# Cross attention with a capacity router: sigmoid for the softmax, centred router columns, new order on VectorE, fallback units across experts

## The edit

In the routing, the exponential of a logit difference is taken as s/(1-s) with s a sigmoid on ScalarE and the rest on VectorE, in place of the power on GpSimd. The router's columns are centred (their mean over the input width is taken off), so that the raw rows give the logits without the mean: two narrow products of transposed x (now sent along with the context) add to the output projection's columns, and the separate product, its eviction and its add are dropped. The groups become 6, 6, 6, 6 and 8 sequences instead of 8, 8, 8, 6 and 2. On VectorE an iteration now starts with the residual and the lower part of the weighted context, ahead of ranking and weight splits. Weight splits of expert 0 and the fallback stand two to an iteration; those of expert 1 move to the first expert unit. The ring of context tiles has four slots instead of five. Ten loads of constants become four. In the expert stage the first two fallback units have buffers of their own and are interleaved: their gate and up products come before the last down product of the expert ahead, their down product inside the next expert's first unit. The last scatters are waited for on SyncE.

```diff
-CX = 3 * H + 2 * C + 2
+CX = 3 * H + 2 * C + 2 + 2 * S
-XS, CS, HR = 8, 5, 16
-GROUPS = ((0, 8), (8, 8), (16, 8), (24, 6), (30, 2))
+XS, CS, HR = 8, 4, 18
+GROUPS = ((0, 6), (6, 6), (12, 6), (18, 6), (24, 8))
+SPLIT_AT = {4: (("F", 0), ("F", 1)), 5: (("F", 2), ("F", 3)), 6: (("F", 4), ("E", 0)), 7: (("E", 1), ("E", 2)),
+            8: (("E", 3), ("E", 4)), 14: (("E", 5),)}
...
-                if b >= 1 and b + 4 < B:
-                    sp.wait_ge(s["av_ps"], b)
-                    load_cx(b + 4)
+                if b >= 1 and b + 3 < B:
+                    sp.wait_ge(s["o_ps"], b)
+                    load_cx(b + 3)
...
-                gp.tensor_tensor(ex[:, j % 2, 0:g, :].rearrange("p g e -> p (g e)"), euler[:, 0:g * E],
-                                 expo[:, 0:g, :].rearrange("p g e -> p (g e)"), ALU.pow).then_inc(s["ex_ok"], 1)
+                sc.activation(sg[:, 0:g, :], expo[:, 0:g, :], ACT.Sigmoid).then_inc(s["ex_ok"], 1)
+                own.link(v.tensor_scalar(om[:, 0, 0:g, :], sg[:, 0:g, :], -1.0, 1.0, ALU.mult, ALU.add))
+                own.link(v.reciprocal(om[:, 1, 0:g, :], om[:, 0, 0:g, :]))
+                own.link(v.tensor_tensor(exj, sg[:, 0:g, :], om[:, 1, 0:g, :], ALU.mult))
...
-            act_e.dma_start(wk_sb[:], wkT.rearrange("(k p) d -> p k d", p=128)).then_inc(s["proj_in"], 16)
-            act_e.dma_start(wq_sb[:], wqT.rearrange("(k p) d -> p k d", p=128)).then_inc(s["proj_in"], 16)
+            act_e.dma_start(small_sb[:], small).then_inc(s["proj_in"], 16)
...
-            def router_y(t):
-                until(pe, s["yw_ok"], t)
-                for h in range(2):
-                    last = mm(ps_y[0:S, 0:E], yT[:, h, :], wr_sb[:, h, :], h == 0, h == 1)
-                last.then_inc(s["yw_ps"], 1)
             def output(b):
                 pe.wait_ge(s["av_ok"], b + 1)
...
+                for h in range(2):
+                    mm(ps_o[0:S, H:HX], xT_of(b)[:, h, :], wrc[:, h, :], False, False)
...
             for b in range(B):
...
                 if b >= 1:
-                    own.wait()
                     add_x(b - 1)
                     stats2(b - 1)
...
+                lower_av(b)
...
+                if b in PART_AT:
+                    part, j = PART_AT[b]
+                    parts[part](j)
...
-                if 8 <= b < 14:
-                    split_lo(0, b - 8)
-                if 17 <= b < 23:
-                    split_lo(1, b - 17)
-                lower_av(b)
...
-                    unit(lo, cut, k, None if no_previous(k) else (k - 1) % 2)
+                    unit(lo, cut, k, None if no_previous(k) else (k - 1) % 2, cut if k - 1 in FBLOCKS else None, single_before(k))
...
+                elif k + 1 < len(FBLOCKS):
+                    pe.wait_ge(s["f_split"], 5)
+                    pe.wait_ge(s["gT_ok"], pe.snap(lo + k + 1))
+                    gate_up_fallback()
+                    down(lo, FBLOCKS[k] % 2, 3)
+                    next_hT(pe.snap(lo + k + 1))
+                    cut = k + 1
                 else:
...
-                    for i in range(2):
-                        pe.wait_ge(yo_ok[i], lo)
-                    with pe.Fori(cut, end) as f:
-                        unit_fallback(f, lo)
+                    with pe.Fori(k, end) as f:
+                        g1 = pe.snap(f + lo + 1)
+                        pe.wait_ge(s["gT_ok"], g1)
+                        gate_up_fallback()
+                        next_hT(g1)
+                        for i in range(2):
+                            pe.wait_ge(fyo_ok[i], f)
+                        down_fallback(pe.snap(f + 1), lo)
                     cut = end
-                    cut1 = pe.snap(cut + 1)
-                    for i in range(2):
-                        pe.wait_ge(fyo_ok[i], cut1)
-                    settle(pe, s["settled"])
```

More of the change, by code:

```diff
@@ L39, with group_of, raw_of, raw_count @@
 LN_EPS, RMS_EPS = 1e-5, 1e-6
[L42 to L48, removed]
+INNER = len(GROUPS) - 1
+LAST = [b0 + g - 1 for b0, g in GROUPS]
+PART_AT = {LAST[j] + 4 + i: (p, j) for j in range(INNER) for i, p in enumerate(("A", "N", "B", "C", "D"))}
+RANK1_AT = {LAST[j] + 6: j for j in range(INNER)}
+RANK2_AT = {LAST[j] + 7: j for j in range(INNER)}
+EXP_AT = {LAST[j] + 6: j for j in range(INNER)}
+ROWS_AT = {LAST[j] + 9 + i: (GROUPS[j][0] + i,) for j in range(INNER - 1) for i in range(GROUPS[j][1])}
+LATE = GROUPS[INNER - 1][0]
+SPLIT_AT = {4: (("F", 0), ("F", 1)), 5: (("F", 2), ("F", 3)), 6: (("F", 4), ("E", 0)), 7: (("E", 1), ("E", 2)),
+            8: (("E", 3), ("E", 4)), 14: (("E", 5),)}
+def group_of(t):
+    return [j for j, (b0, g) in enumerate(GROUPS) if b0 <= t < b0 + g][0]
+def raw_of(e):
+    return 0 if e == 0 else (e + 1) % 2
+def raw_count(e):
+    return 64 * (1 + len([k for k in range(e) if raw_of(k) == raw_of(e)]))
 class Chain:
@@ L81, in until, with build @@
         engine.wait_ge(sem, n)
-def build(nc, x, cx, g2, bvc, wqT, bq, wkT, bk, wvT, wvn, bv, wr, norms, wg, wu, wd, fwg, fwu, fwd, pad, out):
+def build(nc, x, cx, small, wvT, wvn, bv, norms, wg, wu, wd, fwg, fwu, fwd, pad, out):
     stack = ExitStack()
@@ L163, in build @@
         expo = sb("expo", [S, GM, E])
-        ex = sb("ex", [S, 2, GM, E])
+        sg = sb("sg", [S, GM, E])
+        om = sb("om", [S, 2, GM, E])
+        ex = sb("ex", [S, GM, E])
         pm = sb("pm", [S, GM, 2, E])
@@ L253, in no_previous, with single_before @@
             return e == 0 or (e - 1) in FBLOCKS
-        def f_before(e):
-            return sum(1 for b in FBLOCKS if b < e)
+        def single_before(e):
+            return FBLOCKS.index(e - 1) if e - 1 in FBLOCKS[:-1] else None
         block = stack.enter_context(nc.Block())
@@ L324, in _ @@
                     load_x(b + 6)
-                for t in BASE_AT.get(b - 1, ()):
+                for t in ROWS_AT.get(b - 1, ()):
                     store_base(t)
-            for t in range(16, B):
+            for t in ROWS_AT.get(B - 1, ()) + tuple(range(LATE, B)):
                 store_base(t)
@@ L334, in fill @@
                 at = sp.value_load(tot_i[0:1, e:e + 1], min_val=0, max_val=CAP if e < E else N)
-                sp.dma_start(payload[bass.ds(at + PITCH * e, PADS), :], pad[:]).then_inc(tail_in[e], 16)
+                rows = PADS if e < E else FPADS
+                sp.dma_start(payload[bass.ds(at + PITCH * e, rows), :], pad[0:rows]).then_inc(tail_in[e], 16)
             def cumulated(k):
@@ L373, in _ @@
                 else:
-                    end = sp.value_load(fend_i[0:1, k:k + 1], min_val=k + 1, max_val=N // UNIT)
                     units_before = cumulated(FBLOCKS[k] + 1)
                     sp.wait_ge(tail_in[E], 16)
[L377 to L382, removed]
+                    if k + 1 < len(FBLOCKS):
+                        load_unit(sp.snap(units_before + k), FBASE + k * UNIT)
+                        cut = k + 1
+                    else:
+                        end = sp.value_load(fend_i[0:1, 0:1], min_val=k + 1, max_val=N // UNIT)
+                        with sp.Fori(k, end) as f:
+                            load_unit(sp.snap(f + units_before), sp.snap(f * UNIT + FBASE))
+                        cut = end
+            units = cumulated(E)
+            load_unit(sp.snap(units + cut), FBASE)
             for p in range(2):
@@ L385, in _ @@
             sp.wait_ge(s["fill_out"], 16)
+            for i in range(2):
+                all_added, all_fadded = sp.snap(units * 16), sp.snap(cut * 16)
+                sp.wait_ge(added[i], all_added)
+                settle(sp, s["settled"])
+                sp.wait_ge(fadded[i], all_fadded)
+                settle(sp, s["settled"])
         @block.gpsimd
@@ L400, in _ @@
             own.put(gp.iota(dump_i[:], [[S, B]], DUMP, 1))
-            own.put(gp.memset(euler[:], float(np.e)))
+            own.put(gp.memset(x_sb[:, :, H:HX], 0.0))
             own.put(gp.memset(hrow[:, :, H:PAY], 0.0))
@@ L445, in _ @@
                     power2(b - 3)
-                sum_z(b)
                 if b % 2 == 1 and b + 3 < B:
                     power1(b + 3)
[L449 to L452, removed]
+                sum_z(b)
+                for t in ROWS_AT.get(b, ()):
                     scatter_rows(t)
                 own.restart()
[L455 to L464, removed]
+            scatter_rows(LATE)
+            power2(30)
+            for t in range(LATE + 1, B):
                 scatter_rows(t)
@@ L700, in _ @@
                     hi = act_e.value_load(cum_i[0:1, k + 1:k + 2], min_val=2 * k + 2, max_val=MAXU)
-                    unit(lo, cut, k + 1 if 1 <= k < E - 1 else None)
+                    unit(lo, cut, k + 1 if k < E - 1 else None)
                     with act_e.Fori(act_e.snap(lo + 1), hi) as u:
@@ L705, in _ @@
                 else:
-                    end = act_e.value_load(fend_i[0:1, k:k + 1], min_val=k + 1, max_val=N // UNIT)
-                    with act_e.Fori(cut, end) as f:
-                        unit_fallback(f, lo)
```

(133 more changed lines are left out.)

372 lines of the change are left out of this document (142 added, 230 removed).

## The program it belongs to

```python
# attention: sigmoid weights, no softmax over keys
qp = layernorm(x) @ Wq.T + bq;  kp = ctx @ Wk.T + bk;  vp = ctx @ Wv.T + bv
x = x + tanh(g_xattn) * (sigmoid(qp @ kp.T / 8) @ vp)
# feed-forward on h = layernorm(x), N = 3584 tokens, E = 8 experts, capacity 1024
probs = softmax(h @ Wr);  w_topk, e_topk = top_k(probs, 2)
pos = running count of tokens per expert;  keep = pos < 1024
expert(e, t) = gelu(rms(t)*norm_w[e] @ Wg[e]) * (rms(t)*norm_w[e] @ Wu[e]) @ Wd[e] + t
combined = h + sum_k w_topk[k] * expert(e_topk[k], h) * keep[k]
fallback = gelu(rms(h)*f_norm @ fWg) * (rms(h)*f_norm @ fWu) @ fWd + h
x = x + tanh(g_ffn) * where(any dropped, fallback, combined)
```

## Baseline

| what | value |
|---|---|
| time, median of 3 runs | 565.69 us |
| time of the profiled execution | 562.7 us |
| span of the profiled execution | 561.0 us |
| TensorE matmul busy | 437.9 us, 78% |
| VectorE, ScalarE, GpSimd busy | 293.8, 250.0, 265.9 us |
| mean granted TensorE clock | 0.895 of full speed |
| HBM traffic | 56.07 MB read, 24.35 MB written |

### One profiled run, no edit

How to read it: one execution, slowest core, us unless ns; L and a number is a source line. 1 busy time by engine, 2 the same in 40 slices (tenths; PEclk the granted TensorE clock), 3 DMA queues, 4 the chain that set the end, 5 groups by cost and what they waited for, 6 DMA issues and landing times.

```text
span 561.0 us, 10820 instructions
## 1 busy us (share of the span) xinstructions
PE 437.9 (78%) x3364; PEld 404.0 (72%) x3364; DVE 293.8 (52%) x973; ACT 250.0 (45%) x594; POOL 265.9 (47%) x300
## 2 busy tenths in 40 slices
PE   2499989898789985000599769999969999699990
PEld 1478877786668764000599669999959999699990
DVE  2134577867477547312155636557537485465550
ACT  2066666677467635110134415445416463254330
POOL 3024237577967977886023322434442443524342
PEclk9999999999899967555599968999969999989995
DMA  7458454587489224235175632734645625424341
GB/s 256 167 161 276 158 179 129 185 311 210 138 261 305 88 70 150 62 113 183 40 216 115 171 59 40 199 71 77 194 76 118 151 46 113 66 52 56 61 77 19
DMA packets 41790, 75.95 MB, mean 135 GB/s; under 512 B 7045, under 2 KB 27266, under 8 KB 41602
## 3 DMA queue, kind: packets, MB, share of 16 engines
q1 hardware_dynamic: 28256, 59.15, 32.4%
q0 software_dynamic: 11424, 15.41, 16.1%
q10 hardware_dynamic: 2066, 0.86, 0.6%
HBM read 56.07 MB, written 24.35 MB: 143 GB/s over the span
## 4 chain that ended last, share of the span: by engine, by line
PE 55%; POOL 12%; issue 11%; DMA 9%; DVE 5%; ACT 3%; ACTq 1%; DVEq 1%; SPq 1%; POOLq 1%
PE bank L1060 52%; POOL payload L437 5%; POOL ex L428 4%; DMA out<-yo,sidx_now 4%; DMA bv_sb<-bv 3%; PE bank L1181 2%; DMA hg<-payload 1%; PE bank L1072 1%; DVE yo L993 1%; POOL zs L422 1%; POOL out L487 1%; POOL rs L416 1%; DMA payload<-hrow,slot_i 0%; DVE avT L754 0%; POOL zs L423 0%
## 5 line engine op out<-in xcount | busy, mean ns | idle before, releaser
L1060 PE MATMUL bank<-hgT,wg_sb 128*128 128x256 f32 x624 | 94.5, 289 | 8.2 <-DVE yo_fb L1035 4.3
L1060 PE MATMUL bank<-hgT,wu_sb 128*128 128x256 f32 x624 | 92.5, 286 | 0.0
L487 POOL DMA_INDIRECT out<-yo,sidx_now x52 | 81.4, 1565 | 22.5 <-POOL sidx_now L481 13.5
L1060 PEld LDWEIGHTS bank<-hgT,wg_sb 128*128 128x128 f32 x624 | 84.5, 198 | 9.5 <-issue 9.3
L1060 PE MATMUL bank<-wd_sb,act 128*128 128x256 f32 x624 | 85.3, 287 | 0.0
L1060 PEld LDWEIGHTS bank<-hgT,wu_sb 128*128 128x128 f32 x624 | 83.1, 195 | 0.0
L674 ACT ACTIVATE gel<-bank 128x256 f32<-128x256 f32 x104 | 39.9, 384 | 94.7 <-PE bank L1060 89.7
L1060 PEld LDWEIGHTS bank<-wd_sb,act 128*128 128x128 f32 x624 | 78.6, 193 | 0.2 <-DVE act L1005 0.2
L1001 DVE TENSOR_TENSOR bank<-gel,bank 128x256 f32<-128x256 f32 x104 | 44.4, 427 | 60.2 <-ACT gel L674 54.9
L437 POOL DMA_INDIRECT payload<-hrow,slot_i x64 | 61.2, 956 | 18.7 <-issue 17.2
L481 POOL COPY sidx_now<-ring 128x2 int32 x26 | 4.8, 185 | 136.5 <-DVE yo L993 136.5
(11 more groups left out here) (178 smaller groups left out, 736.1 us busy)
## 6 DMA issues: line engine op xcount, KB each, us to landing
cx_sb<-cx SPq DMA_DIRECT2D x32, 760.0 KB, 4.8
hg<-payload SPq DMA_DIRECT2D x31, 272.0 KB, 3.1
payload<-pad SPq DMA_DIRECT2D x9, 544.0 KB, 4.9
x_sb<-x SPq DMA_DIRECT2D x32, 112.0 KB, 4.7
out<-base SPq DMA_DIRECT2D x32, 112.0 KB
raw_g<-wg SPq DMA_DIRECT2D x5, 512.0 KB
raw_u<-wu SPq DMA_DIRECT2D x5, 512.0 KB
raw_d<-wd SPq DMA_DIRECT2D x5, 512.0 KB
```

The source lines that it names most:

```text
L487: gp.indirect_dma_start(out=out, out_offset=bass.IndirectOffsetOnAxis(ap=idx[:, i:i + 1], axis=0), in_=src[:, i, :], in_offset=None, compu ...
L1060: return t_e.matmul(o, l, r, start=first, stop=last)
```

## A guess before measuring

The prediction took TensorE to bound the attention loop, at 5.1 to 5.2 us a batch. Its terms summed to 46 us off 565.7, about 519; it named 518 us, 503 to 536 in 8 of 10 cases.

## Measured

Run time went down by 10.0%.

The changed kernel takes 510.38 us (median of 4 runs, 506.26 to 511.0) where the kernel before takes 565.7 us: a ratio of 0.9003, with a 95% interval of 0.8951 to 0.9055. That is 55.3 us less; 46 (the sum of the forecast's terms) to 48 (the time it named) had been forecast.

The account below looks back on a forecast made before the run.

Parts of the forecast that it names:

- The loop's term: Attention loop: bound by TensorE; power off GpSimd and half the heavy splits out bring it to about 171 us, minus 20.
- the start: Start of the kernel: one packed load of constants and fewer small descriptors give back 6 us.
- the tail: Between loop and expert stage: loses its powers, but the last group grows from two tiles to eight; minus 1 us.
- the end: End of the kernel, after the expert units: 1 us saved.
- the power that the forecast quoted: Attention loop: GpSimd's power for the router's softmax, 10.5 us while the next batches wait for the sum of z.
- The expert stage: Expert stage: two of three fallback units now run inside expert units, saving 18 us together.
- 8, 6 and 4: Expert stage: savings in us taken for the three fallback units, together 18.
- The forecast's way to a slower kernel: Attention loop becomes bound by transfers (larger context, shorter ring): 239 us, kernel about 588 us; chance of slower 0.03.
- The figure of 162: Attention loop: transfer rate in GB/s from 60 to 100 us, used to price batches at 6.2 and 8.4 us.

## Review

### Why the prediction was right, and where its terms were off

The main cause of the measured outcome is the sigmoid in place of the power on GpSimd, followed by the interleaving of the fallback units. With the sigmoid as the only change to the kernel before, the time fell from 565.0 to 539.7 us, 25 of the 55 us in all. Taken out of the changed kernel again, the sigmoid is worth less, 14.9 us (525.3 us with the power instead of 510.4). With the first two fallback units put back between the experts, the changed kernel took 520.3 us, so their interleaving is worth 10. With the small constants loaded in seven pieces it took 519.5 us, so the packing is worth 9. The forecast of 518 us, with 503 to 536, held the 510.4 us, and its direction was right. Its terms add up to 519.7 us; nothing in it leads from there to 518. The loop's term was 3.8 us too large, and those of the start, the tail and the end were together 8.9 too small, so that the errors in part cancelled, which is luck.

**The loop (forecast minus 20, measured minus 16.2 from the second to the last sigmoid of the attention).** The forecast held that TensorE sets the pace at 5.1 to 5.2 us a sequence, and that the power and the weight splits had held it up. For the power this is shown: with the sigmoid alone the loop lost 12.3 of its 178.1 us. The splits' share was not isolated; sequences with splits took 5.9 us in the kernel before. But the power that the forecast quoted, at 89.81 us, was a nearly harmless one: the steps from one sequence to the next around it were 5.9 us, as in the neighbours with weight splits, and one was 6.3. After it GpSimd went straight back to the sums of z that TensorE needs. The second and third power came when GpSimd also had scatters to issue, two per sequence at 0.94 us and about 1.25 us apart; they made steps of 11.1 and 12.5 us. The row named the right culprit without showing what it cost.

The forecast also had no term for TensorE's clock. In these two steps TensorE stood idle for 3.3 and 3.9 us, 2.3 and 3.9 of it for the late sums, and many of the products behind the waits ran at the lower level of the clock: the mean granted clock of the two steps was 0.85 and 0.65, and 1.00 in the step ahead of the first. With the sigmoid alone the loop's clock was 1.00 instead of 0.96, and of its 12.3 us, 6.0 are waiting that is gone and 6.3 are the same products in less time.

Put back into the changed kernel, the power cost its loop only 4.1 us: there it is 8.03 us for a group of 6 instead of 10.6 for 8, and made one step of 8.64 us where the kernel before had 11.1 and 12.5. That the smaller groups are the reason fits, and no run isolated it.

What the forecast left out is also a new wait: with the weights of expert 1 on the way the transfers reached 336 GB/s from 105 to 122 us, a store of the output's base rows, issued behind them, landed after 8.2 us instead of 1.8 to 2.4 us in the quiet tail, ScalarE waited for its buffer, and one step was 7.43 us. With the load issued after the loop that step was 5.36 us, but the kernel took 511.8 us: the wait moved into the tail. The Trainium skill's page "DMA: Bandwidth & Descriptors" says, under "Issuing engines are not separate DMA queues", that transfers issued by ScalarE, SyncE or GpSimd all run on the same 16 DMA engines and interleave. Here SyncE issued both the store and the weights, at a DMA share of 0.94 from 105 to 122 us, so no run shows what other issuing engines would do.

**The start (forecast minus 6, measured minus 10.5).** The term was too small. The second sigmoid of the attention, which ends the start, came at 33.5 us and now comes at 23.0 (19.8 to 23.8 in the runs that left the start alone). The small constants in seven pieces move it to 29.4 us, so some 6 us come from the packing. The rest, 4.1 us, fits that the first scores no longer wait for all constants, which no run isolated. That late constants also lengthen the loop, by 3.6 us, with TensorE waiting 2.4 us for a context tile, was not foreseen.

**The tail (from the last sigmoid of the attention to the first transpose of the expert stage; forecast minus 1, measured minus 4.0).** This is two effects, of which the forecast had the signs and not the sizes: the powers gone are worth 10.4 us (59.2 us before, 48.8 with the sigmoid alone), and the tail of the whole change, 55.2 us, is 6.4 longer than that. The difference between those two kernels includes the larger last group: its eight sequences can be scattered only when their ranking is through, and GpSimd stood still for 6.2 us at 208.4 us waiting for it, as its timeline in the changed kernel shows:

```profile
214.61 0.94 POOL L440 DMA_INDIRECT payload<-hrow,slot_i  x1 [6.18 <-DVEq L838]
```

Smaller last groups were not tried.

**The expert stage (forecast minus 18, measured minus 18.6).** This term was right in size, and in mechanism as far as waiting goes. A crossing is what a fallback unit adds between two expert units. The three crossings took 13.8, 11.4 and 9.8 us and now take 6.7, 5.5 and 4.4; the savings, 7.2, 5.8 and 5.5 us, were forecast as 8, 6 and 4. The forecast took all of a crossing beyond its products' own time for waiting. The profile shows two parts: TensorE is idle for 10.9 us of the stage instead of 20.9, and the same 1,984 products and transposes are busy for 238.1 us instead of 246.7, at a granted clock of 0.98 instead of 0.93. So 8.6 of the 18.6 us are products that no longer run at the lower clock. The end of the kernel gained 2.4 us where 1 was forecast.

**The other side.** The forecast's way to a slower kernel, a loop bound by transfers, did not come about, although each sequence's context grew to 893 KB and the ring of context tiles shrank: the loop moved 233 GB/s on average, above the 162 GB/s on which that warning was priced, and the DMA engines were busy 70% of the time. The figure of 162 had been demand, not a limit. The kernel before itself moved 235 GB/s from 100 to 140 us, so its own trace spoke against that price.

**What stays open.** The narrow products for the centred router columns, VectorE's order and the move of expert 1's splits were not isolated. With the power, the fallback between the experts and the seven pieces all put back into the changed kernel it still took 538.8 us, 26 us below the kernel before, but that remainder also holds the third fallback crossing, the shorter end and the smaller groups. Between the kernel before with the sigmoid alone (loop 165.8 us) and the changed kernel (161.9 us) all these together are worth 3.9 us in the loop.

### What to carry to other kernels

A long instruction on a lightly loaded engine costs little until that engine has other work queued behind it: look at the steps of the main loop around each instance, not at its share of the chain, since the first power here was nearly free and the next two made steps of 11 and 12 us. A wait of TensorE can cost more than its own length: here the products behind the long waits ran at a lower granted clock, and that was half of what the loop gained with the sigmoid, so read busy time and clock of a stage beside its idle time. Price a stage between the same two events in both kernels, and count what a part adds as well as what it removes: the tail won 10.4 us and gave 6.4 back. A transfer that is moved out of a busy stretch takes its wait along if the new place has stores waiting for the same engines.

### What the runs showed of the hardware

The time of GpSimd's power grows with the elements of a partition: 2.95 us for 16, 8.03 for 48, 10.5 to 10.6 for 64, some 160 ns for each further one. On VectorE a product of the same 112x64 shape took 0.22 us, and the reciprocal, its slowest step in the replacement, 0.55 us. The Trainium skill's "GPSIMD Engine Reference", section "Engine selection", gives adds, products and maxima of two inputs on GpSimd as about twice as slow as on VectorE. It names no power; taken for one, it would give 0.44 us, an estimate from that page and the 0.22 us above. The measurement decides: the power took nearly 50 times as long as the VectorE product.

The sigmoid itself was 0.22 to 0.26 us on ScalarE and brought no table load into the loop: ScalarE's table loads in the changed kernel stand at 2.8, 12.8 and 201.6 us, ahead of the loop (23.0 to 184.9 us) and behind it. One sigmoid in the loop, which stands between two scalings of rows in its timeline:

```profile
111.71 0.23 ACT L573 ACTIVATE sg<-expo 112x48 f32<-112x48 f32 x1
```

TensorE's granted clock in the tail is 0.55 to 0.58 in all runs, near the lower of its two levels (1.2 of 2.4 GHz); TensorE was busy for 6.5 to 8.3 us of each tail. In the expert stage the clock was 0.93 in the kernel before and 0.98 in the changed one, 0.94 with the fallback put back between the experts. In the loop of the kernel before it was 0.50, the lower level, from 149.4 to 152.8 and from 197.2 to 207.4 us, the first time just behind a wait of TensorE for GpSimd (2.3 us, up to 149.3) and the second time from within one (3.9 us, up to 198.9); with the sigmoid alone the loop's clock was 1.00.
